# Attention kernel: first-pass tiles two banks wide, second-pass scores in a ring of three single banks, exps in half steps

## The chip, the cores and the metric

The program runs on the 8 cores of one Trainium2 chip. Each core has five engines with their own instruction streams: TensorE (matmuls), VectorE (DVE in the rows), ScalarE (ACT), GpSimd (POOL) and SyncE (SP, which here issues DMAs). They meet only through semaphores. Matmuls write to PSUM, which has 8 banks of 512 fp32 columns on 128 partitions. The metric is the device time in microseconds of the slowest core; lower is better.

## The reference

Two blocks, each attention and a feed-forward part, over x of shape (2, 1024, 512) and a context of shape (2, 2048, 512). The change is in the second block's attention, which has 16 heads of depth 32, a mask over the 2048 keys, and a softmax:

```
q, k, v = split_heads(query @ Wq + bq), split_heads(key @ Wk + bk), split_heads(value @ Wv + bv)
logits = einsum('bhqd,bhkd->bhqk', q, k) / sqrt(32) + mask * -1e9
attn = softmax(logits, axis=-1)
out = einsum('bhqk,bhkd->bhqd', attn, v)
out = out.transpose(0, 2, 1, 3).reshape(b, -1, 512) @ Wo + bo
```

## The kernel before

Each core has one batch and a quarter of its tokens: 256 queries (two tiles of 128) against 2048 keys. The first stage (to about 207 us) computes block one and the keys, values and queries of block two; the third (from 318.5 us) does the output projection and the last feed-forward part. The change is in the second stage, the attention.

Heads are worked in four quads (u = 0 to 3) of four heads. A softmax needs each query's maximum over all keys before the exps, so there are two passes. The **first pass** puts queries on partitions: a tile is one matmul of 128 queries by 512 keys into one bank (line 1071), and VectorE takes its row maximum (line 1205). A head has 2 x 4 such tiles, a quad 32. When a quad's 32 are read, shift_of (lines 1141 to 1158) folds the maxima to one per query and head (row_max), makes a rounded negative of it (shift_hi) and the remainder. The **turn** transposes both by eight small matmuls (line 1235) in two banks, and VectorE copies them as two more rows into the queries q_aug (casts of line 1160), so that the second pass's matmuls subtract the maximum themselves. Quad 0's maxima come from the first stage (early_max, line 756), where two tiles were already read by one instruction of 1024 columns.

The **second pass** puts keys on partitions. A step g (64 of them, 16 per quad) scores 128 keys for the four heads: four matmuls of 256 queries into a pair of banks (line 1265), then one ScalarE exp of 1024 columns into probs (line 1126). There are two such pairs (SECOND), so step g waits for the exp of step g - 2. values(g) multiplies the exps with v_sb (line 1277), and every second step's exps are added, in quads 0 to 2 by GpSimd (line 1102) and in quad 3 by VectorE (line 1166), and summed over keys by matmuls with ones (line 1284).

The order on TensorE is written out. Two steps make a **period** p (32, eight to a quad): second(2p), the first-pass tiles of place 0, second(2p + 1), those of place 1, visit(p - 1), that is the values of two steps and a pair sum, and the tiles of place 2. Two tables (QUAD1_SLOTS, LATER_SLOTS) say how many tiles of the next quad stand at which place of which period; LED tiles come before period 0. Usually five are in a period. Single tiles go round a ring of three banks (FIRST), so a tile waits for the maximum of the third before it (first_read). The turn stands at the head of place 0 of a quad's period 7 (TURN_PERIOD). The last quad's periods have no tiles.

After a quad, ScalarE moves its values and sums out of bank 7 (line 1116), VectorE takes reciprocals in four chunks of 64 columns between the maxima (line 1180, all in one period), GpSimd multiplies (line 1108) and ScalarE adds a bias. SyncE loads the keys of later heads when a quad's last score step is done (second_done).

Of the kernel before, what the change touches and what calls it, by code (L numbers as in the profile page):

```python
# [16 lines left out]
P = 128  # L17
# [7 lines left out]
CT = C // P  # L25
# [147 lines left out]
def memory(nc, ctx):  # L173
# [107 lines left out]
def first_stage(nc, d, s, sh, m, sem):  # L281
# [503 lines left out]
    def tensor(pe):  # L785
# [65 lines left out]
        for step in ORDER:  # L851
# [102 lines left out]
            elif kind == "query1":  # L954
# [18 lines left out]
LATER_SLOTS = {-2: (0, 1, 1), -1: (1, 1, 1), 0: (1, 1, 1), 1: (1, 2, 1), 2: (2, 2, 1), 3: (2, 2, 1), 4: (2, 2, 1),  # L973
               5: (2, 2, 1)}
TURN_PERIOD = QP - 1


def first_pass_order():

    beside = [[[], [], []] for _ in range(PERIODS)]
    before = []
    for u in range(1, QUADS):
        start = (u - 1) * QP
        tiles = [("tile", u, h, t, n) for h in range(HPQ) for t in range(QT) for n in range(NCH)]
# [12 lines left out]
def second_stage(nc, d, s, sh, m, sem):  # L999

    ps = sh.ps
    FIRST, SECOND, BOTH, LAST_SUM = (0, 1, 4), (2, 5), 7, 4
    k_aug, q_aug, v_sb, probs, pair_sum, o_all = m.k_aug, m.q_aug, m.v_sb, m.exps, m.pair_sum, m.o_all
# [18 lines left out]
    SHIFT_STEPS = 4  # L1022

    def pair_ready(j):

        return (pair_added, j + 1) if j < POOL_PAIRS else (pair_by_dve, j - POOL_PAIRS + 1)
# [69 lines left out]
    def gpsimd(pool):  # L1096
        for j in range(POOL_PAIRS + SCALE_AT + 1):
            if j < POOL_PAIRS:
                pool.wait_ge(exp_done, 2 * j + 2)
                if j >= 2:  # L1100
                    pool.wait_ge(*pair_used(j - 2))
                nc.gpsimd.tensor_tensor(pair_sum[j % 2][:, :, :], probs[2 * j % P_SLOTS][:, :, :],  # L1102
                                        probs[(2 * j + 1) % P_SLOTS][:, :, :], ALU.add).then_inc(pair_added, 1)
            if j % QP == SCALE_AT and j >= QP:
                u = j // QP - 1
                pool.wait_ge(inverted, CHUNKS * (u + 1))
                pool.wait_ge(both_moved, u + 1)
                nc.gpsimd.tensor_tensor(o_all[:, u, :], both[:, 0:OWN], inverse[:, :], ALU.mult).then_inc(o_scaled, 1)

    def scalar(act):  # L1110
# [7 lines left out]
        act.wait_ge(turn0_done, 2)  # L1118
        nc.scalar.activation(*shift_rows(0, 1, SECOND[0] + 1), ACT.Copy).then_inc(shift_moved, 1)
        for g in range(STEPS):  # L1120
            act.wait_ge(second_done, g + 1)
            if g >= P_SLOTS:
                act.wait_ge(values_done, g - P_SLOTS + 1)
                act.wait_ge(*pair_ready((g - P_SLOTS) // 2))
            at = SECOND[g % 2]
            nc.scalar.activation(probs[g % P_SLOTS][:, :, :].rearrange("p (a b) q -> p a (b q)", a=2),  # L1126
                                 ps[:, at:at + 2, :], ACT.Exp).then_inc(exp_done, 1)
            if g % 2 == 1 and g >= KT:
                u, at = g // KT - 1, g % KT // 2
                if at == MOVE_AT:  # L1130
                    move_both(u)
                elif at == BIAS_AT:
                    act.wait_ge(o_scaled, u + 1)
                    nc.scalar.activation(o_all[:, u, :], o_all[:, u, :], ACT.Identity, bias=m.bv1[:, u:u + 1]
                                         ).then_inc(o_biased, 1)

    def vector(dve):
# [4 lines left out]
        def shift_of(u):  # L1142
# [4 lines left out]
            else:  # L1147
                dve.wait_ge(first_read, first_at[("tile", u, HPQ - 1, QT - 1, NCH - 1)] + 1)
            v.tensor_reduce(row_max[:, :], (part_max if u else m.early_max)[:, :, :], AX_X, ALU.max
# [12 lines left out]
        def add_pairs(j):  # L1162

            dve.wait_ge(exp_done, 2 * j + 2)
            dve.wait_ge(*pair_used(j - 2))
# [31 lines left out]
        def first(x):  # L1197
# [3 lines left out]
            if x[0] == "turn":  # L1201
                move_shift(x[1], x[2], bank).then_inc(first_read, 1)
# [3 lines left out]
            if (h, t, n) == (HPQ - 1, QT - 1, NCH - 1):  # L1206
                shift_of(u)

        shift_of(0)
        dve.wait_ge(turn0_done, 1)  # L1210
        move_shift(0, 0, SECOND[0]).then_inc(shift_moved, 1)
        for x in before:
            first(x)
        for p in range(PERIODS):
            inverts = list(range(CHUNKS)) if p % QP == INVERT_AT and p >= QP else []
            for place in beside[p]:
# [10 lines left out]
    def tensor(pe):  # L1227
# [10 lines left out]
        def first(x):  # L1238
# [4 lines left out]
            else:  # L1243
                pe.wait_ge(sh.dve_done, DVE_AT[("early", EARLY - 1)])
                pe.wait_ge(sh.act_done, ACT_AT[("v", NCH - 1, CT - 1)])
            if x[0] == "turn":
                last = turn_shift(x[1], x[2], bank)
            else:
                _, u, h, t, n = x
                query_ready(pe, u, h)  # L1250
                head_ready(pe, u, h)
                last = score_tile(ps[:, bank, :], u, h, t, n)
            last.then_inc(first_done, 1)

        def second(g):
            u, kt = divmod(g, KT)
            if kt == 0 and u > 0:
                pe.wait_ge(first_read, first_at[("turn", u, 1)] + 1)
            if g >= 2:
                pe.wait_ge(exp_done, g - 1)  # L1260
            else:
                pe.wait_ge(shift_moved, 2)
                pe.wait_ge(sh.act_done, ACT_AT[("v", NCH - 1, CT - 1)])
            for h in range(HPQ):
                last = mm(ps[:, SECOND[g % 2] + h // 2, h % 2 * OWN:(h % 2 + 1) * OWN],  # L1265
                          k_aug[(u * HPQ + h) % HEAD_SLOTS][:, cols(kt)], q_aug[u][:, h, :], start=True, stop=True)
            last.then_inc(second_done, 1)

        def values(g):
            u, kt = divmod(g, KT)  # L1270
            if kt == 0:
                pe.wait_ge(sh.act_done, ACT_AT[("v", NCH - 1, CT - 1)])
                if u > 0:
                    pe.wait_ge(both_moved, u)
            pe.wait_ge(exp_done, g + 1)
            for h in range(HPQ):
# [31 lines left out]
        def last_visit():  # L1308
# [4 lines left out]
            add_up(probs[(STEPS - 2) % P_SLOTS], LAST_SUM, 0, False, False)  # L1313
            pe.wait_ge(exp_done, STEPS)
            add_up(probs[(STEPS - 1) % P_SLOTS], LAST_SUM, 0, False, True).then_inc(sums_done, 1)
            values(STEPS - 1)

        for half in range(2):
            turn_shift(0, half, SECOND[0] + half).then_inc(turn0_done, 1)
        for x in before:  # L1320
# [20 lines left out]
def third_stage(nc, d, out, sh, m, sem):  # L1341
# [92 lines left out]
    def tensor(pe):  # L1434
# [12 lines left out]
        def turn(t):  # L1447
            pe.wait_ge(ln_done, t + 1)
            if t == 0:
                pe.wait_ge(sh.exp_done, STEPS)  # L1450
            else:
# [140 lines left out]
```

## Time and profile before

| | us |
|---|---|
| median of 3 runs | 354.79 |
| lowest and highest | 351.61, 390.19 |
| the profiled execution | 351.47 |
| its span (core 7, the slowest) | 349.7 |
| second stage, from the first score step to the projection | 208.6 to 318.5 |
| TensorE, VectorE, ScalarE, GpSimd busy | 331.0, 222.5, 150.4, 114.0 |
| granted TensorE clock, core 7 | 0.994 of full speed |

The span runs from the first to the last instruction of the core; the profiled execution's own time is 1.8 us longer. Rows with PE are matmuls, whose ends are modelled, so their starts are the safer reading; rows with PEld are weight loads. A bracket at a row's end gives the engine's idle time before it and what ended it.

### The profile page before, as it was taken

How to read it: one execution, taken by the hardware profiler on the slowest of the kernel's cores; microseconds unless marked ns; L12 is line 12 of the kernel's file. 1: busy time of each engine (PE TensorE's matmuls, PEld its weight loads, DVE VectorE, ACT ScalarE, POOL GpSimd, SP SyncE). 2: the span in 40 equal slices, each digit the busy share in tenths (PEclk: the TensorE clock that was granted, in tenths of full speed). 3: DMA queues.
4: the chain of work that ended last, by engine and by line, in shares of the span. 5: the costliest groups of instructions: out<-in, count | busy, mean ns of one | idle time of the engine just before them, and what ended most of it. 6: DMA issues, size and time to landing. Idle time of an engine off the chain costs nothing.

```text
span 349.7 us, 6343 instructions; the slowest of 8 cores (344.7 to 349.7 us)
## 1 busy us (share of the span) xinstructions
PE 331.0 (95%) x2401; PEld 261.3 (75%) x2401; DVE 222.5 (64%) x383; ACT 150.4 (43%) x235; POOL 114.0 (33%) x94
## 2 busy tenths in 40 slices
PE   0899999999999699999999999999999999999896
PEld 0688889898899688677798876676666666664695
DVE  4474763678735943633738889887887885785411
ACT  1173713214824642051221126456456555883363
POOL 4411210100670143190400005666765766300400
PEclk9999999999999899999999999999999999999999
DMA  6899999642899339740455116208703980000001
GB/s 164 218 339 242 250 206 268 206 158 58 144 266 229 89 84 223 193 101 0 97 119 131 54 50 159 46 2 201 163 0 97 267 271 1 2 2 3 1 12 50
DMA packets 23166, 45.18 MB, mean 129 GB/s; under 512 B 4570, under 2 KB 7642, under 8 KB 21452
## 3 DMA queue, kind: packets, MB, share of 16 engines
q1 hardware_dynamic: 21984, 44.49, 48.8%
q10 hardware_dynamic: 1152, 0.28, 0.7%
q8 instruction: 20, 0.33, 0.4%
q14 instruction: 10, 0.08, 0.1%
HBM read 34.03 MB, written 8.93 MB: 123 GB/s over the span
## 4 chain that ended last, share of the span: by engine, by line
PE 80%; DVE 7%; DMA 6%; ACT 2%; SPq 1%; issue 1%; POOL 1%; ACTq 0%; DVEq 0%
PE ps L162 18%; PE ps L886 12%; PE ps L848 10%; PE ps L1071 9%; PE ps L1277 9%; PE ps L1265 8%; PE ps L1284 4%; DMA scratch_k<-k_part 3%; DMA w_q_v<-in_wq0T 3%; DVE part_max L1205 3%; PE ps L1479 2%; PE ps L920 2%; PE ps L1473 2%; PE ps L1443 2%; DVE probsT L722 1%; DVE inverse L1180 1%
## 5 line engine op out<-in xcount | busy, mean ns | idle before, releaser
L1126 ACT ACTIVATE exps<-ps 128x1024 f32<-128x1024 f32 x64 | 62.9, 1025 | 40.6 <-PE ps L1265 40.6
L1102 POOL TENSOR_TENSOR pair_sum<-exps,exps 128x1024 f32<-128x1024 f32 x24 | 57.2, 2384 | 66.9 <-ACT exps L1126 66.9
L1205 DVE TENSOR_REDUCE part_max<-ps 128x1 f32<-128x512 f32 x96 | 61.3, 681 | 13.7 <-PE ps L1071 13.4
L1071 PE MATMUL ps<-k_aug,q_aug 100*128 100x512 f32 x128 | 48.1, 429 | 0.8 <-DVE part_max L1205 0.7
L886 PE MATMUL ps<-w_kv,ctxT 128*128 128x512 f32 x192 | 48.5, 396 | 0.0
L162 PE MATMUL ps<-ctxT,w_kv 128*128 128x512 f32 x192 | 45.0, 392 | 0.0
L886 PEld LDWEIGHTS ps<-w_kv,ctxT 128*128 128x128 f32 x192 | 35.8, 188 | 8.5 <-issue 0.5
L1265 PEld LDWEIGHTS ps<-q_aug,k_aug 100*128 100x128 f32 x256 | 36.9, 188 | 6.9 <-issue 2.1
L162 PEld LDWEIGHTS ps<-ctxT,w_kv 128*128 128x128 f32 x192 | 35.6, 188 | 7.3
L1265 PE MATMUL ps<-q_aug,k_aug 100*128 100x256 f32 x256 | 40.5, 286 | 0.0
L1277 PE MATMUL ps<-exps,v_sb 128*32 128x256 f32 x512 | 34.4, 385 | 0.0
L1071 PEld LDWEIGHTS ps<-k_aug,q_aug 100*128 100x128 f32 x128 | 23.0, 188 | 14.8 <-DVE part_max L1205 10.9
L559 ACT ACTIVATE v_sb<-ps 128x512 f32<-128x512 f32 x16 | 9.6, 598 | 48.1 <-PE ps L886 48.0
L556 ACT ACTIVATE k_part<-ps,bk 128x512 fp32r<-128x512 f32 x16 | 10.9, 689 | 31.5 <-PE ps L162 26.1
L162 PEld LDWEIGHTS ps<-folded,ctxT 128*128 128x128 f32 x192 | 23.4, 189 | 0.2
L162 PE MATMUL ps<-folded,ctxT 128*128 128x258 f32 x192 | 23.5, 282 | 0.0
L708 DVE SCALAR_TENSOR_TENSOR k_part<-ps,bk,k_part 128x512 fp32r<-128x512 f32 x16 | 11.8, 740 | 18.1 <-ACT k_part L556 16.8
L756 DVE TENSOR_REDUCE early_max<-ps 128x1 f32<-128x1024 f32 x16 | 19.5, 1224 | 5.2 <-PE ps L1071 5.2
L1277 PEld LDWEIGHTS ps<-exps,v_sb 128*32 128x32 f32 x512 | 13.5, 109 | 12.4 <-issue 5.4
L920 PE MATMUL ps<-exps_high,ctx_high 128*128 128x258 f32 x64 | 18.9, 295 | 2.9 <-DVE ctx_low L729 2.9
L920 PE MATMUL ps<-exps_high,ctx_low 128*128 128x258 f32 x64 | 18.8, 294 | 0.0
L920 PE MATMUL ps<-exps_low,ctx_high 128*128 128x258 f32 x64 | 18.7, 293 | 0.0
(193 smaller groups left out, 499.6 us busy)
## 6 DMA issues: line engine op xcount, KB each, us to landing
k_aug<-scratch_k SPq DMA_DIRECT2D x48, 256.0 KB
scratch_k<-k_part SPq DMA_DIRECT2D x32, 256.0 KB, 6.6
stage<-in_ctxT SPq DMA_DIRECT2D x4, 1024.0 KB, 20.3
stage<-in_ctx SPq DMA_DIRECT2D x4, 1024.0 KB, 11.7
q_aug<-q_part SPq DMA_DIRECT2D x48, 32.0 KB, 1.9
w_q_v<-in_wq0T SPq DMA_DIRECT2D x1, 1024.0 KB, 9.9
w_k<-in_wk SPq DMA_DIRECT2D x1, 1024.0 KB, 14.5
stage<-in_wk SPq DMA_DIRECT2D x1, 1024.0 KB, 18.5
```

The costliest lines, as they stand in the source:

```text
L162: last = nc.tensor.matmul(out, w, x, start=(k == 0), stop=(k == len(pairs) - 1))
L756: v.tensor_reduce(m.early_max[:, i // 2, i % 2:i % 2 + 1], ps[:, at:at + 2, :].rearrange("p n k -> p (n k)"), AX_X, ALU.max).then_inc(dve_ ...
L848: last = mm(out, w, x, start=(k == 0), stop=(k == len(pairs) - 1))
L886: last = mm(out, w, x, start=(j == 0), stop=(j == len(pairs) - 1))
L920: last = mm(ps[:, c, 0:NT], rows[a][:, k, cols(c)], exps[b][:, k, :], start=(n + k + i == 0), stop=(n == NCH - 1 and k == CT - 1 and i == ...
L1071: return nc.tensor.matmul(out, q_aug[u][:, h, cols(t)], k_aug[(u * HPQ + h) % HEAD_SLOTS][:, n * 512:(n + 1) * 512], start=True, stop=True)
L1102: nc.gpsimd.tensor_tensor(pair_sum[j % 2][:, :, :], probs[2 * j % P_SLOTS][:, :, :], probs[(2 * j + 1) % P_SLOTS][:, :, :], ALU.add).then_ ...
L1126: nc.scalar.activation(probs[g % P_SLOTS][:, :, :].rearrange("p (a b) q -> p a (b q)", a=2), ps[:, at:at + 2, :], ACT.Exp).then_inc(exp_do ...
L1205: v.tensor_reduce(part_max[:, h * QT + t, n:n + 1], ps[:, bank, :], AX_X, ALU.max).then_inc(first_read, 1)
L1265: last = mm(ps[:, SECOND[g % 2] + h // 2, h % 2 * OWN:(h % 2 + 1) * OWN], k_aug[(u * HPQ + h) % HEAD_SLOTS][:, cols(kt)], q_aug[u][:, h, : ...
L1277: last = mm(ps[h * HD:(h + 1) * HD, BOTH, 0:OWN], v_sb[kt // CT][:, kt % CT, (u * HPQ + h) * HD:(u * HPQ + h + 1) * HD], probs[g % P_SLOTS ...
L1284: last = mm(ps[h * HD:(h + 1) * HD, bank, at:at + OWN], ones[:, 0:HD], exps[:, h, :], start=begin, stop=end, skip_group_check=True)
```

## The change

- A first-pass tile is two matmuls into two neighbouring banks, with one semaphore and one maximum of 1024 columns over both: 16 tiles a quad, in two double banks (0 and 1, 2 and 3). The tables place one tile in each of places 0 and 1 of periods 0 to 6, with one more in place 2 of period 5; quad 1 has one tile ahead of period 0.
- Second-pass scores go round three single banks (4, 5, 6). Half a step (two heads) is one bank, one exp of 512 columns and one count of second_done and exp_done. Whoever waited for a step's exps waits for twice the count.
- The turn comes once, in one double bank, behind the second score step of period 7 (place 1). Its two casts give one count of first_read.
- The reciprocals are split over periods 1 and 2 of the next quad, and GpSimd's multiply and ScalarE's bias come one period later.
- The sum of the last quad moves from bank 4 to bank 3.

```diff
-MOVE_AT, INVERT_AT, SCALE_AT, BIAS_AT = 0, 1, 2, 3
+MOVE_AT, SCALE_AT, BIAS_AT = 0, 3, 4
+INVERT_CHUNKS = {1: [0, 1], 2: [2, 3]}
...
-LED = 3
-QUAD1_SLOTS = {p: (2, 2, 1) for p in range(6)}
...
+LED = 1
+WIDE_TILES = 2
+QUAD1_SLOTS = {0: (1, 1, 0), 1: (1, 1, 0), 2: (1, 1, 0), 3: (1, 1, 0), 4: (1, 1, 0), 5: (1, 1, 1), 6: (1, 1, 0)}
...
-        at = beside[start + TURN_PERIOD][0]
-        at[0:0] = [("turn", u, 0), ("turn", u, 1)]
+        beside[start + TURN_PERIOD][1].append(("turn", u))
...
-    FIRST, SECOND, BOTH, LAST_SUM = (0, 1, 4), (2, 5), 7, 4
+    FIRST, SECOND, BOTH, LAST_SUM = (0, 2), (4, 5, 6), 7, 3
...
         for g in range(STEPS):
-            act.wait_ge(second_done, g + 1)
             if g >= P_SLOTS:
                 act.wait_ge(values_done, g - P_SLOTS + 1)
                 act.wait_ge(*pair_ready((g - P_SLOTS) // 2))
-            at = SECOND[g % 2]
-            nc.scalar.activation(probs[g % P_SLOTS][:, :, :].rearrange("p (a b) q -> p a (b q)", a=2),
-                                 ps[:, at:at + 2, :], ACT.Exp).then_inc(exp_done, 1)
+            for half in range(2):
+                i = 2 * g + half
+                act.wait_ge(second_done, i + 1)
+                nc.scalar.activation(probs[g % P_SLOTS][:, 2 * half:2 * half + 2, :].rearrange("p b q -> p (b q)"),
+                                     ps[:, SECOND[i % len(SECOND)], :], ACT.Exp).then_inc(exp_done, 1)
...
-            v.tensor_reduce(part_max[:, h * QT + t, n:n + 1], ps[:, bank, :], AX_X, ALU.max).then_inc(first_read, 1)
+            v.tensor_reduce(part_max[:, h * QT + t, n:n + 1], ps[:, bank:bank + 2, :].rearrange("p n k -> p (n k)"), AX_X,
+                            ALU.max).then_inc(first_read, 1)
...
-            if g >= 2:
-                pe.wait_ge(exp_done, g - 1)
...
-            for h in range(HPQ):
-                last = mm(ps[:, SECOND[g % 2] + h // 2, h % 2 * OWN:(h % 2 + 1) * OWN],
-                          k_aug[(u * HPQ + h) % HEAD_SLOTS][:, cols(kt)], q_aug[u][:, h, :], start=True, stop=True)
-            last.then_inc(second_done, 1)
+            for half in range(2):
+                i = 2 * g + half
+                if i >= len(SECOND):
+                    pe.wait_ge(exp_done, i - len(SECOND) + 1)
+                for h in (2 * half, 2 * half + 1):
+                    last = mm(ps[:, SECOND[i % len(SECOND)], h % 2 * OWN:(h % 2 + 1) * OWN],
+                              k_aug[(u * HPQ + h) % HEAD_SLOTS][:, cols(kt)], q_aug[u][:, h, :], start=True, stop=True)
+                last.then_inc(second_done, 1)
```

TensorE's order in period 7 of quad 1, from its first score step to the visit (the lines 1071 and 1081 are first-pass tiles, 1235 and 1248 the turn, 1265 and 1282 the score steps). Before:

```order
L1265 MATMUL ps<-q_aug_125,k_aug_114 128x256 [waits exp_done]
L1265 MATMUL ps<-q_aug_125,k_aug_115 128x256
L1265 MATMUL ps<-q_aug_125,k_aug_116 128x256
L1265 MATMUL ps<-q_aug_125,k_aug_117 128x256
L1235 MATMUL ps<-ident,shift 98x128 [waits shift_step,first_read]
L1235 MATMUL ps<-ident,shift 98x128 x3
L1235 MATMUL ps<-ident,shift 98x128 [waits shift_step,first_read]
L1235 MATMUL ps<-ident,shift 98x128 x3
L1071 MATMUL ps<-k_aug_112,q_aug_127 128x512 [waits q_loaded12,head_loaded2,q_rows_loaded3,first_read]
L1265 MATMUL ps<-q_aug_125,k_aug_114 128x256 [waits exp_done]
```

Of the change, at the same place:

```order
L1282 MATMUL ps<-q_aug_125,k_aug_114 128x256 [waits exp_done]
L1282 MATMUL ps<-q_aug_125,k_aug_115 128x256
L1282 MATMUL ps<-q_aug_125,k_aug_116 128x256 [waits exp_done]
L1282 MATMUL ps<-q_aug_125,k_aug_117 128x256
L1282 MATMUL ps<-q_aug_125,k_aug_114 128x256 [waits exp_done]
L1282 MATMUL ps<-q_aug_125,k_aug_115 128x256
L1282 MATMUL ps<-q_aug_125,k_aug_116 128x256 [waits exp_done]
L1282 MATMUL ps<-q_aug_125,k_aug_117 128x256
L1248 MATMUL ps<-ident,shift 98x128 [waits shift_step,first_read]
L1248 MATMUL ps<-ident,shift 98x128 x3
L1248 MATMUL ps<-ident,shift 98x128 [waits shift_step]
L1248 MATMUL ps<-ident,shift 98x128 x3
```

The turn moved behind both score steps, and each score step waits for exps twice. The periods of the last quad show the same eight score matmuls with their four waits side by side, with the visit right behind them. In the other quads a tile stands between the steps, as in period 0 of quad 1 of the change:

```order
L1282 MATMUL ps<-q_aug_125,k_aug_114 128x256 [waits exp_done,first_read]
L1282 MATMUL ps<-q_aug_125,k_aug_115 128x256
L1282 MATMUL ps<-q_aug_125,k_aug_116 128x256 [waits exp_done]
L1282 MATMUL ps<-q_aug_125,k_aug_117 128x256
L1081 MATMUL ps<-k_aug_118,q_aug_126 128x512 [waits first_read]
L1081 MATMUL ps<-k_aug_118,q_aug_126 128x512
L1282 MATMUL ps<-q_aug_125,k_aug_114 128x256 [waits exp_done]
L1282 MATMUL ps<-q_aug_125,k_aug_115 128x256
L1282 MATMUL ps<-q_aug_125,k_aug_116 128x256 [waits exp_done]
L1282 MATMUL ps<-q_aug_125,k_aug_117 128x256
```

Here two matmuls of one tile moved together between the steps, with one wait for a maximum.

## Rows read from the trace of the kernel before

**Rows 1.** The page: busy time of the engines, and the chain by engine.
```profile
PE 331.0 (95%) x2401; PEld 261.3 (75%) x2401; DVE 222.5 (64%) x383; ACT 150.4 (43%) x235; POOL 114.0 (33%) x94
...
PE 80%; DVE 7%; DMA 6%; ACT 2%; SPq 1%; issue 1%; POOL 1%; ACTq 0%; DVEq 0%
```
**Rows 2.** VectorE by line and form: operation, count | busy us, mean ns | idle.
```profile
L1205 DVE TENSOR_REDUCE part_max<-ps 128x1 f32<-128x512 f32 x96 | 61.3, 681 | 13.7 <-PE ps L1071 13.4
L756 DVE TENSOR_REDUCE early_max<-ps 128x1 f32<-128x1024 f32 x16 | 19.5, 1224 | 5.2 <-PE ps L1071 5.2
```
**Rows 3.** TensorE's timeline, quad 0, period 2: start us, duration us, line, count.
```profile
216.00 0.64 PE L1265 MATMUL ps<-q_aug,k_aug 100*128 100x256 f32 x4
216.48 0.63 PE L1071 MATMUL ps<-k_aug,q_aug 100*128 100x512 f32 x2
216.94 0.64 PE L1265 MATMUL ps<-q_aug,k_aug 100*128 100x256 f32 x4
...
218.09 1.07 PE L1277 MATMUL ps<-exps,v_sb 128*32 128x256 f32 x16
...
219.52 0.50 PE L1071 MATMUL ps<-k_aug,q_aug 100*128 100x512 f32 x1
219.86 0.28 PE L1265 MATMUL ps<-q_aug,k_aug 100*128 100x256 f32 x1
```
**Rows 4.** TensorE's timeline, quad 1: starts of periods 1, 2 and 3.
```profile
241.61 0.63 PE L1265 MATMUL ps<-q_aug,k_aug 100*128 100x256 f32 x4
...
245.11 0.64 PE L1265 MATMUL ps<-q_aug,k_aug 100*128 100x256 f32 x4
...
249.46 0.40 PE L1265 MATMUL ps<-q_aug,k_aug 100*128 100x256 f32 x2
```
**Rows 5.** TensorE's timeline, quad 0: starts of periods 0 and 1.
```profile
208.59 0.73 PE L1265 MATMUL ps<-q_aug,k_aug 100*128 100x256 f32 x4
...
211.75 0.63 PE L1265 MATMUL ps<-q_aug,k_aug 100*128 100x256 f32 x4
```
**Rows 6.** Timelines of TensorE and ScalarE in the last quad.
```profile
301.67 1.37 PE L1265 MATMUL ps<-q_aug,k_aug 100*128 100x256 f32 x8
302.97 1.07 PE L1277 MATMUL ps<-exps,v_sb 128*32 128x256 f32 x16
303.98 1.21 PE L1265 MATMUL ps<-q_aug,k_aug 100*128 100x256 f32 x8
...
306.55 0.39 PE L1265 MATMUL ps<-q_aug,k_aug 100*128 100x256 f32 x1
...
299.71 0.60 ACT L1116 ACTIVATE bo<-ps 128x512 f32<-128x512 f32 x1 [0.24 <-issue]
...
302.45 1.94 ACT L1126 ACTIVATE exps<-ps 128x1024 f32<-128x1024 f32 x2 [0.20 <-PE ps L1265]
```
**Rows 7.** A pair sum's weight loads in quad 3; the projection in the chain.
```profile
298.96 0.16 PEld L1284 LDWEIGHTS ps<-pair_sum,ones 128*32 128x32 f32 x8 [0.47 <-POOL pair_sum L1102]
...
318.51 7.06 PE ps L1443 x16
```
**Rows 8.** ScalarE by line and form, as in rows 2.
```profile
L1126 ACT ACTIVATE exps<-ps 128x1024 f32<-128x1024 f32 x64 | 62.9, 1025 | 40.6 <-PE ps L1265 40.6
...
L556 ACT ACTIVATE k_part<-ps,bk 128x512 fp32r<-128x512 f32 x16 | 10.9, 689 | 31.5 <-PE ps L162 26.1 <-DMA scratch_k<-k_part 5.3
L559 ACT ACTIVATE v_sb<-ps 128x512 f32<-128x512 f32 x16 | 9.6, 598 | 48.1 <-PE ps L886 48.0
```
**Rows 9.** GpSimd's and VectorE's timelines around the shift, quads 0 and 1.
```profile
230.24 2.38 POOL L1102 TENSOR_TENSOR pair_sum<-exps,exps 128x1024 f32<-128x1024 f32 x1 [1.45 <-ACT exps L1126]
...
231.17 1.47 DVE L1152 TENSOR_SCALAR shift_hi<-row_max 128x8 fp32r<-128x8 f32 x1
...
232.75 0.16 DVE L1155 SCALAR_TENSOR_TENSOR shift<-row_max,shift_hi 128x8 f32<-128x8 f32 x1
...
234.65 1.04 PE L1235 MATMUL ps<-ident,shift 128*98 128x128 f32 x8
...
259.86 2.38 POOL L1102 TENSOR_TENSOR pair_sum<-exps,exps 128x1024 f32<-128x1024 f32 x1 [1.44 <-ACT exps L1126]
...
262.16 0.17 DVE L1152 TENSOR_SCALAR shift_hi<-row_max 128x8 fp32r<-128x8 f32 x1
```
**Rows 10.** The turn in the chain, quad 0, and the casts in VectorE's timeline.
```profile
234.81 0.88 PE ps L1235 x8
...
235.29 1.31 DVE L1160 CAST q_aug<-ps 2x512 fp32r<-2x512 f32 x2 [0.21 <-PE ps L1235]
```

More of the change, by code:

```diff
@@ L985, in first_pass_order @@
         start = (u - 1) * QP
-        tiles = [("tile", u, h, t, n) for h in range(HPQ) for t in range(QT) for n in range(NCH)]
+        tiles = [("tile", u, h, t, n) for h in range(HPQ) for t in range(QT) for n in range(WIDE_TILES)]
         slots = QUAD1_SLOTS if u == 1 else LATER_SLOTS
@@ L1022, in second_stage, with exps_of @@
     SHIFT_STEPS = 4
+    def exps_of(g):
+        return exp_done, 2 * (g + 1)
     def pair_ready(j):
@@ L1067, in head_ready, with shift_bank @@
         pe.wait_ge(head_loaded[head % HEAD_SLOTS], 32 + 48 * (head // HEAD_SLOTS + 1))
+    def shift_bank(u, half):
+        return half + FIRST[first_at[("turn", u)] % len(FIRST) if u > 0 else 1]
     def score_tile(out, u, h, t, n):
@@ L1098, in gpsimd @@
             if j < POOL_PAIRS:
-                pool.wait_ge(exp_done, 2 * j + 2)
+                pool.wait_ge(*exps_of(2 * j + 1))
                 if j >= 2:
@@ L1147, in shift_of @@
             else:
-                dve.wait_ge(first_read, first_at[("tile", u, HPQ - 1, QT - 1, NCH - 1)] + 1)
+                dve.wait_ge(first_read, first_at[("tile", u, HPQ - 1, QT - 1, WIDE_TILES - 1)] + 1)
             v.tensor_reduce(row_max[:, :], (part_max if u else m.early_max)[:, :, :], AX_X, ALU.max
@@ L1162, in add_pairs @@
         def add_pairs(j):
-            dve.wait_ge(exp_done, 2 * j + 2)
+            dve.wait_ge(*exps_of(2 * j + 1))
             dve.wait_ge(*pair_used(j - 2))
@@ L1201, in first @@
             if x[0] == "turn":
-                move_shift(x[1], x[2], bank).then_inc(first_read, 1)
+                move_shift(x[1], 0, bank)
+                move_shift(x[1], 1, bank + 1).then_inc(first_read, 1)
                 return
             _, u, h, t, n = x
-            v.tensor_reduce(part_max[:, h * QT + t, n:n + 1], ps[:, bank, :], AX_X, ALU.max).then_inc(first_read, 1)
-            if (h, t, n) == (HPQ - 1, QT - 1, NCH - 1):
+            v.tensor_reduce(part_max[:, h * QT + t, n:n + 1], ps[:, bank:bank + 2, :].rearrange("p n k -> p (n k)"), AX_X,
+                            ALU.max).then_inc(first_read, 1)
+            if (h, t, n) == (HPQ - 1, QT - 1, WIDE_TILES - 1):
                 shift_of(u)
@@ L1214, in vector @@
         for p in range(PERIODS):
-            inverts = list(range(CHUNKS)) if p % QP == INVERT_AT and p >= QP else []
+            inverts = list(INVERT_CHUNKS.get(p % QP, [])) if p >= QP else []
             for place in beside[p]:
@@ L1244, in first @@
                 pe.wait_ge(sh.dve_done, DVE_AT[("early", EARLY - 1)])
-                pe.wait_ge(sh.act_done, ACT_AT[("v", NCH - 1, CT - 1)])
             if x[0] == "turn":
-                last = turn_shift(x[1], x[2], bank)
-            else:
[L1249 to L1252, printed above, removed]
+                for half in range(2):
+                    last = turn_shift(x[1], half, bank + half)
+            else:
+                _, u, h, t, pair = x
+                if (t, pair) == (0, 0):
+                    query_ready(pe, u, h)
+                    head_ready(pe, u, h)
+                for i in range(2):
+                    last = score_tile(ps[:, bank + i, :], u, h, t, 2 * pair + i)
             last.then_inc(first_done, 1)
@@ L1257, in second @@
             if kt == 0 and u > 0:
-                pe.wait_ge(first_read, first_at[("turn", u, 1)] + 1)
-            if g >= 2:
-                pe.wait_ge(exp_done, g - 1)
-            else:
+                pe.wait_ge(first_read, first_at[("turn", u)] + 1)
+            if g == 0:
                 pe.wait_ge(shift_moved, 2)
                 pe.wait_ge(sh.act_done, ACT_AT[("v", NCH - 1, CT - 1)])
-            for h in range(HPQ):
-                last = mm(ps[:, SECOND[g % 2] + h // 2, h % 2 * OWN:(h % 2 + 1) * OWN],
-                          k_aug[(u * HPQ + h) % HEAD_SLOTS][:, cols(kt)], q_aug[u][:, h, :], start=True, stop=True)
-            last.then_inc(second_done, 1)
+            for half in range(2):
+                i = 2 * g + half
[5 more added lines that the diff above has]
+                last.then_inc(second_done, 1)
         def values(g):
@@ L1274, in values @@
                     pe.wait_ge(both_moved, u)
-            pe.wait_ge(exp_done, g + 1)
+            pe.wait_ge(*exps_of(g))
             for h in range(HPQ):
@@ L1318, in tensor @@
         for half in range(2):
-            turn_shift(0, half, SECOND[0] + half).then_inc(turn0_done, 1)
+            turn_shift(0, half, shift_bank(0, half)).then_inc(turn0_done, 1)
         for x in before:
@@ L1449, in turn @@
             if t == 0:
-                pe.wait_ge(sh.exp_done, STEPS)
+                pe.wait_ge(sh.exp_done, 2 * STEPS)
             else:
```

14 lines of the change are left out of this document (7 added, 7 removed).

## The prediction

> **What bounds the kernel now.** I read the page first. TensorE is busy for 95% of the span and the chain of waits runs 80% over it [rows 1]; VectorE has 64%, ScalarE 43%, so only idle or slowed TensorE time is worth anything here, and the change takes no matmul away. All of it lies in the second stage, which runs from the score step at 208.59 us [rows 5] to 318.5 us, where the projection begins [rows 7]. I then took the stage as 32 periods of two score steps, eight to a quad, and compared the starts of neighbouring periods in TensorE's timeline, because the busy share hides waits that are folded into a matmul's modelled end.
>
> A steady period of quad 0 takes 219.86 - 216.00 = 3.86 us (3.84 to 3.86 over nine alike ones) [rows 3]. In it a score step of four matmuls takes 0.48, two first-pass matmuls 0.46 (0.235 each), and the visit (values of two steps and a pair sum) 1.43, from 218.09 to 219.52. With four first-pass matmuls instead of five the period is 245.11 - 241.61 = 3.50 [rows 4]. That one waits for nothing: 0.94 + 4 x 0.235 + 1.43 = 3.31, and 0.19 for going into and out of the visit. A fifth matmul makes 3.74, so the steady period holds 0.11 of waiting.
>
> The same account gives every wait of the stage. Period 0 has five first-pass matmuls and no visit, 2.11 us of work, and takes 211.75 - 208.59 = 3.16: 1.05 lost, while VectorE drains tiles. Period 1 takes 4.25 [rows 3, 5]: 0.5 lost. Nine steady ones lose 0.11 each, 1.0. The two with four reciprocals among the tiles (249.46 - 245.11 = 4.35) lose 0.6 each [rows 4]. In the last quad, which has no tiles, the period from 301.67 takes 2.31 where 0.94 + 1.00 for the values + 0.20 = 2.14 are work, and the one from 303.98 takes 2.57, which is 2.14 and a sum of 0.43 [rows 6]: 0.3 of waiting over the quad; one sum waits for GpSimd, about 0.2 (0.47 in the row, of which some is the usual gap between weight loads) [rows 7]. Sum: 1.05 + 0.5 + 1.0 + 1.2 + 0.3 + 0.2 = 4.3 us. **Nothing in this change can give back more**, since that is all the stage waits for: 1.2% of the time.
>
> **First pass.** Two matmuls now fill two banks and one maximum reads 1024 columns: 48 maxima in place of 96. Price: 1.224 us each, the row of the early tiles of just this form, against 2 x 0.681 [rows 2]. VectorE saves at most 6.6 us of busy time, which is not on the path. Two wide tiles a period (four matmuls) cost VectorE 2.45 of 3.50 us, and each double bank is read over 1 us before its refill is due, so the 0.11 and the 0.6 go (reciprocals are split over two periods: 2.45 + 1.1 is 3.5, just cleared). The matmul count per quad is the same. In period 0 TensorE has 1.88 us of work and the ring of tiles does not hold it; the exps do a little, 0.4 us over periods 0 and 1 with the first pair sum. So 4.3 us are removed and 0.4 comes back there. A third wide tile in period 5 delays one later tile by 0.1, three times: 0.3.
>
> **Exps in halves.** No trace row has an exp of 512 columns. A ScalarE copy of 512 columns from PSUM takes 0.598, and with a bias and rounding 0.689; a 1024-column exp takes 1.025 [rows 8], whose half, 0.51, is the lower bound. I take 0.60, because two 1024 exps in a row take 1.94, so the fixed part is small and a copy's slope (1.025 - 0.598 over 512 columns) fits the exp. ScalarE then needs some 2.2 of 3.50 us: never the bound by its sum.
>
> **But the ring of scores gets smaller: three banks for four halves.** The fourth half of a period waits for the exp of its first half. Two halves' matmuls are done 0.545 us after the period's first weight load: an exp of a whole step starts 302.45 - 301.67 = 0.78 after it [rows 6], less two matmuls of 0.1175. The exp ends at 0.545 + 0.60 = 1.145, and a load can follow at 1.20. In quads 0 to 2 a wide tile stands between the steps, so the fourth half comes at 0.94 + 0.235 = 1.175: just cleared, 0.02 x 21 = 0.4 us. In the last quad, eight periods, there is no tile between, and it comes at 6 x 0.1175 = 0.705: **0.49 us of waiting in each, 3.9 us**. The old ring of two whole steps cost 0.17 in such a period. With 0.51 for an exp it is 0.40 x 8 = 3.2, with 0.689 it is 0.58 x 8 = 4.7 and 0.11 x 21 = 2.3 more in the earlier quads. After the move of the sums (ScalarE copy of 0.60 at 299.71, which the exps queue behind [rows 6]) the first exp is 0.25 later, in three periods: 0.7 in all.
>
> **The turn of the shift.** It moves from between the two score steps of period 7 to behind both, while the last tile moves from period 5 to the end of period 6. VectorE reads that tile until 0.5 after period 7 begins; then come the row maximum and shift_hi. In quad 0 of before shift_hi took 1.47 instead of 0.17, and ended at 232.64, where GpSimd's pair sum, begun at 230.24, ended at 232.62; in quad 1 it began at 262.16 and the pair sum ended at 262.24 [rows 9]. So far it cost nothing, since the turn came at 234.65, 1.7 us after the shift was ready. Now the pair sum of period 6 begins 2.65 after that period's start (the fourth half exp) and ends 2.38 later, 5.03, which is 1.63 after period 7 begins (period 6 being 3.40). shift_hi reaches VectorE at 0.7 and is caught; copy and remainder end 0.3 later, so the turn starts at 1.97 (the remainder ends at 232.91, 0.29 after the pair sum, and a load follows 0.05 later) where TensorE stands ready at 0.94: **1.03 us in each of three quads, 3.1 us**. Queued behind it on TensorE is the visit, which starts as much later. The turn itself costs what it did (0.88), and the two casts of 1.31 behind it [rows 10] hide under the visit and a tile, except in the third quad, which has no tile: 0.15. If nothing blocks shift_hi, it is ready at 1.2, and the score ring holds TensorE until 1.43 anyway: 0.49 per quad, 1.5.
>
> The rows show one long shift_hi that ends 0.02 after GpSimd's sum, and a short one that began 0.08 before the recorded end of such a sum. The Trainium skill (SBUF — State Buffer, "Who interferes with whom") says that a VectorE instruction in a two-port mode, or with two SBUF inputs, and a GpSimd one share one port pair as an exclusive lock: the one that starts first blocks the other whole. By that rule the three turns are caught, 3.1 us; read as an accident of quad 0 they cost 1.5.
>
> **Sum.** Removed 4.3. Added 0.4 + 0.3 + 3.9 + 0.4 + 0.7 + 3.1 + 0.15 = 8.95. Net +4.7 us. The profiled execution took 351.47 us (span 349.7 and 1.8 around it), so 356.2. The median shown, 354.79, is of three runs of which the lowest is 351.61; the profiled one is like that one, and a repeat can lie 3 us above.
>
> **Rivals.**
> 1. The last quad doesn't wait: TensorE's modelled times hide that the fourth half is not so early, or the exp starts sooner. For: the old periods lose only 0.17. Against: the ring is one bank shorter than a period's need. Time: 356.2 - 3.9 - 0.7 = 351.6.
> 2. shift_hi is not caught: 356.2 - 1.6 = 354.6. Against: the row of quad 0.
> 3. Both fail, and the change is what its waits removed: 351.47 - 4.3 + 0.4 + 0.3 = about 347.9, still within 2%.
> 4. Slower by over 2%: the half exp is dear, for ScalarE's fixed part or because two semaphores a step stand in its queue. Place: the fourth half of every period. From 0.58 us on, each 0.1 us costs 21 x 0.1 in quads 0 to 2 and 0.8 in the last. At 0.689 the time is 356.2 + 1.9 + 0.7 = 358.8, over the bound; at 0.80 it is 362. The bound of 2% (358.5) is crossed at about 0.68. Against: the copy row of 0.598.
>
> **Chances.** Forecast 0.50, rival 1 0.12, rival 2 0.13, rival 3 0.07, rival 4 0.18. The range holds the first, second and fourth up to 0.75 us an exp: 351 to 361; the forecast's own is 354.5 to 358. About 2% is what a measurement of this kernel can tell from no change. Faster by over 2% would need under 344.5, more than all waits of the stage: 0.02. Slower: 0.17, rival 4 with a little of the forecast, less its mild half. Within: 0.81.
>
> **What would show it.** Periods of quads 0 to 2 without a turn at 3.50 to 3.55; period 0 near 1.9. Periods of the last quad at about 2.65 and 3.1 with TensorE waiting for exps before its seventh score matmul. shift_hi at about 1 us in each quad, ending with a pair sum, and TensorE idle for VectorE before each turn. Half exps at 0.60. I am wrong if period 7 takes no more than 4.0 us (its work is 0.94 + 0.88 + 1.43 + 0.47 + 0.20 = 3.92), or if the last quad is not longer than the 21.8 us that it has from 296.75 to 318.5.

## The result and the profile after

The change took 357.58 us (median of four; 355.23 to 360.33) against 353.20 (median of four; 350.64 to 390.19) for the kernel before on the same chips. The ratio is 1.0205, with a 95% interval of 1.0158 to 1.0252. It is slower, and the interval leaves open on which side of 2% it lies, up to which I had called it no change. (In some executions of either kernel some of the cores take 12 us or more longer, in the two traces that caught it ahead of the second stage; ratios leave these out, so a ratio is not the quotient of the medians, and three of the experiments have none.)

The page of the change, core 7: busy time, the chain by engine, and the groups that answer to [rows 1, 2, 8].

```profile
PE 333.5 (93%) x2401; PEld 262.6 (74%) x2401; DVE 218.9 (61%) x335; ACT 153.3 (43%) x299; POOL 113.7 (32%) x94
...
PE 84%; DMA 7%; ACT 3%; DVE 2%; issue 1%; POOL 1%; SPq 1%; ACTq 0%; DVEq 0%
...
L1137 ACT ACTIVATE exps<-ps 128x512 f32<-128x512 f32 x128 | 66.1, 606 | 41.3 <-PE ps L1282 41.3
...
L1217 DVE TENSOR_REDUCE part_max<-ps 128x1 f32<-128x1024 f32 x48 | 56.4, 1215 | 18.1 <-PE ps L1081 18.1
```

The half exp takes 0.606 us and the wide maximum 1.215, as priced (0.60 and 1.224). VectorE fell from 7% to 2% of the chain and ScalarE rose from 2% to 3%: TensorE now waits less for VectorE and more for ScalarE.

The second stage is the clean measure. In TensorE's timeline of the change it begins and ends here:

```profile
210.19 0.75 PE L1282 MATMUL ps<-q_aug,k_aug 100*128 100x256 f32 x4 [0.22 <-ACT q_aug L1129]
...
325.83 0.70 PE L1460 MATMUL ps<-wo,o_all 128*128 128x512 f32 x1
```

325.83 - 210.19 = 115.64 us, against 318.44 - 208.59 = 109.85 before. On the other seven cores it is 115.62 to 115.68 against 109.81 to 109.89, while its start differs between the cores of one execution by 5 us before and 7 us in the change. What follows it is 31.2 to 31.3 us in both. So the change costs 5.8 us on every core, all in this stage, and I compare experiments by the stage first. Of the 7.4 us by which core 7's span grew, 1.6 came before the stage; that is less than the cores of one execution differ there, and e10 looks at it again.

The periods (us, by the starts of their first score matmuls) show where the 5.8 us lie:

```
          before                                     change
quad 0    3.16 4.26 3.85 3.84 3.84 3.50 3.15 4.16    2.00 3.76 3.61 3.61 3.61 4.17 3.58 4.88
quad 1    3.27 3.50 4.35 3.85 3.86 3.85 3.04 4.14    3.57 3.67 3.60 3.61 3.59 4.18 3.57 4.89
quad 2    3.26 3.49 4.35 3.85 3.85 3.85 2.46 3.45    3.57 3.65 3.61 3.60 3.60 4.18 3.56 4.37
quad 3    2.78 2.14 2.30 2.58 2.15 2.72 2.13 4.89    3.14 2.77 2.71 3.14 2.70 3.14 2.71 5.29
```

(The last figure of quad 3 includes the stage's tail.) Quad by quad the change is -0.5, +0.8, +1.6 and +3.9 us. Part of the middle is only work that moved: a later quad's tiles used to begin in period 6 of the quad before, and now begin at the end of its period 7.

The last quad, in the timelines of TensorE's matmuls and of all engines; it answers to [rows 6].

```profile
306.14 0.98 PE L1282 MATMUL ps<-q_aug,k_aug 100*128 100x256 f32 x6
...
306.76 2.07 ACT L1137 ACTIVATE exps<-ps 128x512 f32<-128x512 f32 x4 [0.64 <-PE ps L1282]
307.41 0.30 PEld L1282 LDWEIGHTS ps<-q_aug,k_aug 100*128 100x128 f32 x2 [0.50 <-ACT exps L1137]
...
307.85 1.07 PE L1294 MATMUL ps<-exps,v_sb 128*32 128x256 f32 x16
```

Six score matmuls go, then the weight loads of the fourth half stand for 0.50 us until the first exp, begun at 306.76, has ended; before, eight went in one piece (the row at 301.67 in [rows 6]). Period 7 of quad 0, answering to [rows 9], in the timeline of all engines:

```profile
233.61 2.37 POOL L1112 TENSOR_TENSOR pair_sum<-exps,exps 128x1024 f32<-128x1024 f32 x1 [1.66 <-ACT exps L1137]
...
234.53 0.77 PEld L1282 LDWEIGHTS ps<-q_aug,k_aug 100*128 100x128 f32 x6 [0.41 <-issue]
...
234.67 0.17 DVE L1160 TENSOR_REDUCE row_max<-part_max 128x8 f32<-128x16 f32 x1
234.88 1.13 DVE L1163 TENSOR_SCALAR shift_hi<-row_max 128x8 fp32r<-128x8 f32 x1
...
236.40 0.83 PEld L1248 LDWEIGHTS ps<-ident,shift 128*98 128x98 f32 x8 [0.30 <-issue]
```

shift_hi begins 0.35 us after the period's start and lasts until 236.01, where the pair sum ends (235.98); the turn starts 1.87 us after the period's start. row_max, a VectorE instruction of about the same size, ran under the same pair sum in 0.17 us, so it is not every VectorE instruction that is held up. The trace names no releaser for TensorE's wait ahead of the turn; that it is a wait for the shift is read from the order of the rows, and tested in e1.

### The profile page after: what moved, and what is told of

It is laid out like the page before. It is cut to its first block, busy times and chain, and to the rows that moved or that the text cites. A ratio compares the mean times of both kernels' runs of the same rounds, so it can differ in the third digit from the quotient of the medians.

```text
span 357.1 us, 6187 instructions; the slowest of 8 cores (350.1 to 357.1 us)
## 1 busy us (share of the span) xinstructions
PE 333.5 (93%) x2401; PEld 262.6 (74%) x2401; DVE 218.9 (61%) x335; ACT 153.3 (43%) x299; POOL 113.7 (32%) x94
## 4 chain that ended last, share of the span: by engine, by line
PE 84%; DMA 7%; ACT 3%; DVE 2%; issue 1%; POOL 1%; SPq 1%; ACTq 0%; DVEq 0%
PE ps L162 20%; PE ps L886 12%; PE ps L1282 10%; PE ps L848 9%; PE ps L1294 9%; PE ps L1081 9%; DMA scratch_k<-k_part 4%; PE ps L1301 4%; DMA w_q_v<-in_wq0T 3%; PE ps L920 2%; PE ps L1496 2%; PE ps L1490 2%; PE ps L1460 2%; ACT exps L1137 2%; PE ps L1248 1%
## 5 line engine op out<-in xcount | busy, mean ns | idle before, releaser
L1137 ACT ACTIVATE exps<-ps 128x512 f32<-128x512 f32 x128 | 66.1, 606 | 41.3 <-PE ps L1282 41.3
L1217 DVE TENSOR_REDUCE part_max<-ps 128x1 f32<-128x1024 f32 x48 | 56.4, 1215 | 18.1 <-PE ps L1081 18.1
L1282 PE MATMUL ps<-q_aug,k_aug 100*128 100x256 f32 x256 | 46.7, 303 | 3.8 <-ACT exps L1137 3.6
L1081 PE MATMUL ps<-k_aug,q_aug 100*128 100x512 f32 x128 | 41.5, 406 | 0.0
L556 ACT ACTIVATE k_part<-ps,bk 128x512 fp32r<-128x512 f32 x16 | 10.9, 689 | 31.5 <-PE ps L162 31.5
L1081 PEld LDWEIGHTS ps<-k_aug,q_aug 100*128 100x128 f32 x128 | 20.6, 189 | 4.0 <-DVE part_max L1217 1.2
```

Of the source, the lines that this page charges most:

```text
L1081: return nc.tensor.matmul(out, q_aug[u][:, h, cols(t)], k_aug[(u * HPQ + h) % HEAD_SLOTS][:, n * 512:(n + 1) * 512], start=True, stop=True)
L1137: nc.scalar.activation(probs[g % P_SLOTS][:, 2 * half:2 * half + 2, :].rearrange("p b q -> p (b q)"), ps[:, SECOND[i % len(SECOND)], :], A ...
L1282: last = mm(ps[:, SECOND[i % len(SECOND)], h % 2 * OWN:(h % 2 + 1) * OWN], k_aug[(u * HPQ + h) % HEAD_SLOTS][:, cols(kt)], q_aug[u][:, h, ...
```

## Experiments

Every edit is on the change, or on the kernel before where it says so.

**e1: GpSimd's pair sum waits for the shift.**

```diff
                 pool.wait_ge(*exps_of(2 * j + 1))
+                if j % QP == QP - 2:
+                    pool.wait_ge(shift_step, (j // QP + 2) * SHIFT_STEPS)
```

> The change, with GpSimd's pair sum of each quad's period 6 (pairs 6, 14, 22) held until the shift is ready. The measure is the stage: from the first score matmul to the first matmul of the projection, 109.85 us before and 115.64 us in the change (on all eight cores within 0.1). Theory: shift_hi is slow because GpSimd's pair sum blocks it. Then it takes 0.17 us instead of 1.13 in all four quads, the turn starts 0.3 us earlier (the score ring holds TensorE until then), the pair sum ends later and takes 0.1 of it back: stage 115.0 to 115.3. Rival: shift_hi is slow for a reason of its own. Then it stays at 1.13, the pair sum starts after it and comes 0.6 us late for its matmuls in each of three quads: stage about 117.4.

Measured: stage 114.97 to 115.07 us; time 355.42 us, ratio 1.0172 (1.0082 to 1.0262). Core 7's timeline, the same place as above:

```profile
228.29 0.77 PEld L1284 LDWEIGHTS ps<-q_aug,k_aug 100*128 100x128 f32 x6 [0.41 <-issue]
...
228.64 0.17 DVE L1165 TENSOR_SCALAR shift_hi<-row_max 128x8 fp32r<-128x8 f32 x1
...
229.22 4.71 POOL L1114 TENSOR_TENSOR pair_sum<-exps,exps 128x1024 f32<-128x1024 f32 x2 [3.50 <-DVE shift L1168]
229.57 0.30 PEld L1284 LDWEIGHTS ps<-q_aug,k_aug 100*128 100x128 f32 x2 [0.50 <-ACT exps L1139]
...
229.81 0.89 PEld L1250 LDWEIGHTS ps<-ident,shift 128*98 128x98 f32 x8
```

The same instruction, again 0.35 after the period's start, takes 0.17 us when no pair sum runs, in all three quads. That GpSimd's pair sum holds it up is shown. In the first two quads the turn moved from 1.87 and 1.88 to 1.52 after the start, and no further: the score ring holds the two matmuls before it until 1.28. In the third quad the turn moved only from 1.89 to 1.79, since the ring holds those two until 1.55 there; why its exps start 0.28 us later than in the other two the trace does not show.

**e2: six banks for the last quad's scores.** The functions score_bank and score_free, left out here, give a half's bank and the exp that it has to wait for.

```diff
+    LAST_HALF, LAST_RING = 2 * (STEPS - KT), SECOND + (0, 1, 2)
...
-                    pe.wait_ge(exp_done, i - len(SECOND) + 1)
+                    pe.wait_ge(exp_done, score_free(i))
...
-                    last = mm(ps[:, SECOND[i % len(SECOND)], h % 2 * OWN:(h % 2 + 1) * OWN],
+                    last = mm(ps[:, score_bank(i), h % 2 * OWN:(h % 2 + 1) * OWN],
```

> The change, but in the last quad the scores go round six single banks (4, 5, 6 and the three first-pass banks 0, 1, 2, which are free by then). Theory: the periods of the last quad are 0.57 us too long because the fourth half of each waits for the exp of the first in a ring of three. Then they fall from 2.71 and 3.14 to 2.14 and 2.57 us, the stage from 115.64 to 111.0. Rival: exps in halves are the bound there in their own right. Then the periods stay above 2.4 and 2.8 us and the stage above 113.

Measured: stage 111.07 to 111.18, time 353.87 us, ratio 1.0103 (1.0031 to 1.0175). TensorE's timeline in the last quad:

```profile
304.76 1.22 PE L1295 MATMUL ps<-q_aug,k_aug 100*128 100x256 f32 x8
305.91 1.07 PE L1307 MATMUL ps<-exps,v_sb 128*32 128x256 f32 x16
306.91 1.22 PE L1295 MATMUL ps<-q_aug,k_aug 100*128 100x256 f32 x8
```

The eight matmuls are in one piece again and the period is 2.15 us, where the same one took 2.71 in the change and 2.30 before ([rows 6]); the shortest of before take 2.13 to 2.15 too. The exps are the same 128 halves. So the ring of three, and not the halves, cost 4.5 us.

**e3 and e4: half steps alone, on the kernel before, in rings of four and of three banks.** Its single-bank tiles, its turn and its reciprocals stay.

```diff
-    FIRST, SECOND, BOTH, LAST_SUM = (0, 1, 4), (2, 5), 7, 4
+    FIRST, SECOND, BOTH, LAST_SUM = (0, 1, 4), (2, 3, 5, 6), 7, 4
```

with SECOND = (2, 3, 5) in e4, and the loops over halves of the change.

> The kernel before, with half-step scores and exps alone, in a ring of four single banks (2, 3, 5, 6), the same four banks as its two pairs. Theory: exps in halves cost nothing by themselves; with four banks no half waits and the 0.3 us of waits in the last quad go: stage 109.5 (109.85 before), time within 0.3% of before. Rival: the smaller exps and their semaphores cost on their own, 0.1 us in each of 24 periods or more: stage 112 or more.

> As the one with four banks, but a ring of three (2, 3, 5). Theory: only the ring's size costs, and only where no first-pass tile stands between the steps and the period starts behind a visit: eight periods of the last quad, 0.57 us each. Stage 109.5 + 4.6 = 114.1, time 1.2% over before. Its earlier quads start each period behind a tile, so their fourth half is just in time. Rival: the ring costs in every period (0.1 in 21 more): stage 116.

Measured: e3 has a stage of 109.3 to 109.4, 348.85 us against 349.89, ratio 0.9967 (0.9930 to 1.0004); e4 116.3 to 116.45, 355.23 us, ratio 1.0188 (1.0120 to 1.0256). Taking one bank from the ring costs 7.0 us with nothing else changed, more than the whole change. e3 did what was expected. e4 was 2.3 us over my figure and near the rival's. Its last quad's periods are the change's (2.71 and 3.14). Its steady periods stayed at 3.84, which looks as if their fourth half did not wait; it does. Weight loads of the second score step and of the first-pass tiles behind it, at the same place of a steady period of quad 0, e3 above and e4 below (both core 5):

```profile
220.74 0.65 PEld L1268 LDWEIGHTS ps<-q_aug,k_aug 100*128 100x128 f32 x4
...
221.68 0.19 PEld L1071 LDWEIGHTS ps<-k_aug,q_aug 100*128 100x128 f32 x1 [0.17 <-DVE part_max L1206]
```

```profile
217.45 0.76 PEld L1268 LDWEIGHTS ps<-q_aug,k_aug 100*128 100x128 f32 x4
...
218.14 0.43 PEld L1071 LDWEIGHTS ps<-k_aug,q_aug 100*128 100x128 f32 x2
```

In e4 the four loads take 0.11 us longer: the last two start at 217.91, 0.05 behind the end of the period's first exp (217.86), the same distance as in the change. The second tile behind them, which in e3 waits 0.17 us for a maximum, then waits no more. So the rival's 0.1 us in every period was there, and hidden in a wait that the single-bank tiles had anyway; the wide tiles of the change took that cover away. The rest of the 2.3 us sits in the periods of quads 0 to 2 that have one tile or none between the score steps, which I had overlooked: period 6 of quad 0 went from 3.15 to 3.71, periods 0 and 1 of quad 1 from 3.27 and 3.50 to 3.60 and 3.84. TensorE's weight loads in that period 6:

```profile
227.93 0.77 PEld L1268 LDWEIGHTS ps<-q_aug,k_aug 100*128 100x128 f32 x6 [0.41 <-issue]
229.20 0.30 PEld L1268 LDWEIGHTS ps<-q_aug,k_aug 100*128 100x128 f32 x2 [0.50 <-ACT exps L1127]
```

So the price of the wait goes by what stands between the two score steps: with nothing 0.57 us, with one matmul of 512 columns 0.33, with two of them 0.10, which shows in the period's length only where no other wait swallows it.

**e5: both wide tiles between the steps in periods 0 to 4.**

```diff
-QUAD1_SLOTS = {0: (1, 1, 0), 1: (1, 1, 0), 2: (1, 1, 0), 3: (1, 1, 0), 4: (1, 1, 0), 5: (1, 1, 1), 6: (1, 1, 0)}
+QUAD1_SLOTS = {0: (2, 0, 0), 1: (2, 0, 0), 2: (2, 0, 0), 3: (2, 0, 0), 4: (2, 0, 0), 5: (1, 1, 1), 6: (1, 1, 0)}
```

and LATER_SLOTS alike.

> The change, with both wide tiles between the two score steps in periods 0 to 4 of each quad, none behind the second; periods 5 to 7 as in the change. Theory: the steady period of 3.61 holds 0.10 us of waiting of its fourth half for its first exp (a sum of the work gives 3.50), because one wide tile between the steps is 0.1 too short. With two the fourth half comes 0.47 later: periods 2, 3 and 4 fall to 3.51, stage from 115.64 to about 114.2. Rival: the 0.10 is what two more waits and smaller exps cost wherever they stand. Then the periods stay at 3.61 and the stage at 115.6.

Measured: stage 115.8 to 116.0, ratio 1.0188 (1.0105 to 1.0271). The periods in question did fall to 3.50 and 3.51 (eleven of them), the value that the sum of work gives; but period 1 of quad 0 rose from 3.76 to 4.14, and period 0 of quads 1 and 2 from 3.57 to 4.04. The step on the fourth half is right and the stage's figure (114.2) wrong, since I had not looked at the ends of the stretch. Behind the turn, the place-2 tile and VectorE's casts are still ahead of a pair of tiles. In period 1 of quad 0, ahead of which there is no visit, TensorE's weight loads wait 0.42 us for an exp, then 0.38 for a maximum and 0.33 (0.21 in the change) for the first pair sum.

**e6: a tile ahead of the turn.** LATER_SLOTS begins with -1: (1, 0, 0) in place of (0, 0, 1).

> The change, with the next quad's first tile of quads 2 and 3 moved from behind the visit of period 7 to between its two score steps, ahead of the turn. Theory: TensorE waits there anyway, first for the score ring, then for the shift that GpSimd's pair sum holds back to 1.8 us after the period's start, so the tile's 0.47 us fit into the wait: period 7 falls from 4.88 to 4.4 us in the first two quads, stage to 114.7. Rival: the tile's maximum stands ahead of the casts on VectorE and the turn's result comes 1.2 us later, for which the next score step waits: period 7 and the first wait of the next quad take the 0.47 back, stage 115.6 or more.

Measured: stage 114.6 to 114.8, ratio 1.0115 (1.0045 to 1.0185); period 7 fell from 4.88 and 4.89 to 4.37 and 4.38 in the first two quads. The wait before the turn was long enough to hold a tile of 0.47 us, as expected; 0.45 is left of it (4.37 less the 3.92 that the prediction gives as the period's work).

**e7: all cures together.** The edits of e1 and e2, and

```diff
-LATER_SLOTS = {-1: (0, 0, 1), 0: (1, 1, 0), 1: (1, 1, 0), 2: (1, 1, 0), 3: (1, 1, 0), 4: (1, 1, 0), 5: (1, 1, 1),
-               6: (1, 1, 0)}
+LATER_SLOTS = {-1: (1, 0, 1), 0: (2, 0, 0), 1: (2, 0, 0), 2: (2, 0, 0), 3: (2, 0, 0), 4: (2, 0, 0), 5: (2, 0, 0),
+               6: (2, 0, 0)}
```

with QUAD1_SLOTS as in e5.

> All cures at once, on the change: pair sums 6, 14 and 22 held until the shift is ready, six banks for the scores of the last quad, both wide tiles between the steps in periods 0 to 4 (in the later quads to 6), the next quad's first tile ahead of the turn in period 7, another behind it, no third tile in period 5 of the later quads. Theory: the waits are what the change costs, and the rest of it saves the tile waits of before. Work without waits is 105.6; there stay 0.4 at the start, 0.3 for quad 1's third tile, 0.6 in period 7 of the third quad, 0.1 to 0.3 for held pair sums: stage 107.0 to 107.6, 2.5 us under before, time 0.993 of before. Rival: VectorE, whose tiles then come in pairs, is the next to be waited for: stage 109 or more, no better than before.

Measured: stage 109.1 to 109.3 us, where 107.0 to 107.6 was expected; ratio 0.9989 (0.9954 to 1.0025). The rival was right: VectorE came next. Period 0 of quad 1, timeline of all engines on core 1:

```profile
240.49 3.49 DVE L1232 TENSOR_REDUCE part_max<-ps 128x1 f32<-128x1024 f32 x3 [0.79 <-PE ps L1094]
...
241.77 0.73 PE L1094 MATMUL ps<-k_aug,q_aug 100*128 100x512 f32 x2 [0.38 <-DVE part_max L1232]
```

Three maxima in a row follow the casts, and the second tile of the pair waits for the bank that the first of them reads. (In period 1 of quad 0 it is not VectorE alone: the waits are those of e5.)

**e8: one tile a place where VectorE is behind.** On e7: periods 0 and 1 of QUAD1_SLOTS and period 0 of LATER_SLOTS are (1, 1, 0) again.

> As the kernel with all cures, but with one wide tile in each place, as in the change, in periods 0 and 1 of quad 0 and in period 0 of quads 1 and 2. Theory: paired tiles there wait for VectorE, which is behind the casts of the turn (or at the start behind the first tiles), 0.4 us in period 1 of quad 0 and 0.55 in period 0 of quads 1 and 2 (4.14 and 4.05 us); one tile a place brings these back to 3.76 and 3.57: stage from 109.2 to 107.9, 1.9 us under before, time 0.9945 of before. Rival: VectorE's lag comes back in the next period with a pair: stage 109.

> The same kernel as e8_places, timed again, since the times there were disturbed for the kernel before as well. Theory: the stage is 107.7 us, 2.15 under the 109.86 of before on every core, and nothing else differs, so the time is 0.994 of before. Rival: a shorter stage is given back elsewhere; then the ratio is 1.00 with a stage of 107.7.

> The same kernel as e8_places, timed once more for its ratio. Theory: a stage of 107.7 us in place of 109.86 and nothing given back elsewhere: ratio 0.994. Rival: the rest of the program takes the 2.1 us back: 1.00.

Measured: stage 107.7 to 107.8 us on all eight cores of each of e8, e9 and e11 (107.9 was expected), 2.1 under before; the lag did not come back. e8 and e9 have no ratio; e11 gives 347.74 us (median) against 350.83, ratio 0.9925 (0.9896 to 0.9954), which holds the expected 0.994. This kernel is faster than the one before, by less than the 2% called no change. Its page, busy time and chain:

```profile
PE 327.5 (95%) x2401; PEld 261.3 (76%) x2401; DVE 216.6 (63%) x335; ACT 154.5 (45%) x299; POOL 113.9 (33%) x94
...
PE 84%; DMA 6%; DVE 4%; ACT 2%; POOL 1%; SPq 1%; issue 1%; ACTq 0%; DVEq 0%
```

In e11's profile the periods are 3.50 or 3.51 in 14 of quads 0 to 2, 2.14 and 2.58 in quad 3, and 4.58, 4.59 and 4.33 with the turns.

**e10: the change once more.**

> The change itself, on the same chip as e9. Theory: its stage of 115.64 us is 5.8 longer than before and all of its loss, so the ratio is 1.016 to 1.017. Rival: it loses in the first stage too (in the first profile core 7 begins its scores 1.6 us later); then the ratio is 1.02 or more.

It has no ratio. The profile has a stage of 115.60 to 115.69 us on the eight cores, and scores that begin at 203.4 to 206.2, no later than before (203.7 to 208.6). Two of its executions (354.43 and 354.95 us) can be set against five of before on that chip (348.78 to 351.44, mean 350.42): they are 4.3 us apart, less than the stage's 5.8. So nothing speaks for a loss in the first stage, though two executions do not exclude it. The ratio of 1.0205 has the 1.0165 that 5.8 us make within its interval; what it has above that is not explained by the stage, and may be spread.

## Why the prediction was right or wrong

The range holds the result and both waits that the prediction named are there, but the forecast was too mild: 356.2 on 351.47 is a ratio of 1.0135, under the measured interval, and of the stage's +5.8 us it gave +4.7. For the table I took each period of the change less its work at the prediction's prices, and the last quad less that of e2:

| waits of the change, us | forecast | measured |
|---|---|---|
| periods 0 and 1 of quad 0 | 0.4 | 0.4 |
| other periods of quads 0 to 2 without a turn (margin, third tiles, moves) | 1.2 | 2.2 |
| the three periods with a turn | 3.25 | 2.85 |
| last quad (ring, one move) | 4.1 | 4.5 |

The sum is 10.0 in place of 8.95, and less the 4.3 of before it makes 5.7. Terms were missed in both directions, so that the total came as near as it did is in part luck.

- **What bounds the kernel, and 4.3 us of waits to remove.** Held. e3 removes only the last quad's waits and gains 0.5. With the new waits taken away (e8) the wide tiles bring the stage 2.1 us under before, with 2.1 us of waits left by the same account (0.9 of them in the third quad's period with the turn), in line with 4.3.
- **First pass.** Held: 1.215 us a maximum; TensorE's weight loads for tiles wait 1.2 us for maxima over the whole run, 10.9 before; the start takes 2.00 + 3.76 against 3.16 + 4.26, which is 1.66 us gained, 0.47 of it two matmuls fewer in these periods.
- **The ring in the last quad.** The mechanism was right, the term mis-sized: 0.57 a period in place of 0.49, 4.6 in place of 3.9. The step that failed is "two halves' matmuls are done 0.545 us after": the exp starts 0.62 after the first load (306.76 - 306.14). I had taken two matmuls of 0.1175 off the 0.78 of a whole step, and the delay shrank by 0.16 only.
- **"Just cleared, 0.02 x 21 = 0.4" in the earlier quads.** Wrong by the same 0.07, which here decides: the load is free at 1.27 and due at 1.175, so it waits 0.10 in nearly every period. Of the 2.2 us in the table some 1.8 are this wait, by what the third tiles (0.1 each, as forecast) and the moves leave; that is 1.4 over the forecast and the largest miss. Of the signs that the prediction named for itself, periods at 3.50 to 3.55, this one failed: they take 3.60 and 3.61. e5 shows the cause: with two tiles between the steps they take 3.50. e4 shows that the same ring would not have lengthened the steady periods of the kernel before, as its tile waits swallow such a wait.
- **The move of the sums, 0.7.** Wrong: about 0.06 in each of three periods (2.77 against 2.71). The exps start 0.06 later, not 0.25: the copy ends 0.79 after the period's first load, and the first exp behind it starts at 0.68, before that recorded end.
- **shift_hi is caught.** Right in mechanism (1.13 in three quads, the turn at 1.87, forecast 1.97), and near in size, 2.85 in place of 3.1. Its times were off in part: shift_hi starts at 0.35 and not 0.7, the pair sum ends at 1.45 and not 1.63, and the turn starts 0.42 behind that and not 0.34. It was caught for 1.13 us and not the 1.47 of [rows 9] because it came later in the pair sum (1.27 after its start, 0.93 there). e1 shows the cause; it also bears out that only part is GpSimd's: removing it gives back 0.6 us in all, since the ring stands behind it.
- **By the Trainium skill's rule** (SBUF — State Buffer, "Who interferes with whom") a GpSimd instruction that holds the shared port pair blocks a VectorE instruction in a two-port mode whole. The traces agree as far as they show it: shift_hi takes 1.13 us with a pair sum and 0.17 without (e1). In which mode it runs, no run here shows.
- **Rivals.** The first (no wait in the last quad) fell with e2, the second with e1, and the third with both. The fourth needed a half exp of 0.68; it took 0.606. Its place was right though, the fourth half of every period, and 0.07 us of start did nearly what 0.08 us of exp would have done. For that I had given slower by over 2% too little weight: the sum stood on a margin of 0.02 us in 21 periods, and such a margin has to be priced as if lost.

## What to carry to other kernels

When buffers are cut into halves, count them in halves: two pairs are four halves, and a ring of three makes the last producer of a round wait for the first consumer. Write down, period by period, what stands between the two, since the steady period says nothing of those with fewer tiles. A period that doesn't get longer is no proof that a new wait is absent: in e4 it hid in an older one, and came out when the change removed that. A VectorE instruction like shift_hi, tiny but on a chain to TensorE, should be tried away from a long GpSimd one; and where two waits end near the same time, removing one gives back only what the other leaves. If a stage has the same length on every core of every run, compare that length and not the program's time.

## What the runs showed of the hardware that was not expected

- An instruction of 8 columns waited up to 1.3 us for a GpSimd one of 1024: shift_hi took 1.47 us before, 1.12 to 1.16 in the change and e6, by how much of the pair sum was left, and 0.17 in e1. Under the same pair sum row_max took 0.17.
- Halving an exp costs ScalarE little: four of 512 columns in a row take 2.07 us, two of 1024 take 1.94.
- The second stage's length repeats within 0.13 us (107.66 to 107.79 on the 24 cores of e8, e9 and e11), while its start spreads by 2 us over the cores of e11's execution and by 20 over those of e9's.
